# A selective-scan and feed-forward kernel: new ends of the pipeline, du on GpSimd, and a new order of all engines

**Profiler page.** How to read it: one execution, slowest core, us unless ns; L and a number is a source line. 1 busy time by engine, 2 the same in 40 slices (tenths; PEclk the granted TensorE clock), 3 DMA queues, 4 the chain that set the end, 5 groups by cost and what they waited for, 6 DMA issues and landing times.

```text
span 1245.3 us, 18497 instructions
## 1 busy us (share of the span) xinstructions
PE 1041.1 (84%) x4801; PEld 679.3 (55%) x4801; DVE 1075.9 (86%) x972; ACT 1057.9 (85%) x1433; POOL 1026.4 (82%) x1303
## 2 busy tenths in 40 slices
PE   2375899898989989798989989898989989877965
PEld 1144556565656556465656556565656647555533
DVE  0499999999999999999999999999999999999510
ACT  3676789999999998898989899898989899986765
POOL 4575889999999999889798979889798988888432
PEclk9786899999999999999999999999999999999987
DMA  4457474746556564647555474746565574743100
GB/s 139 179 186 232 145 253 141 239 150 228 176 193 210 170 229 157 237 152 224 163 193 199 168 234 150 238 145 217 174 195 195 162 242 146 247 142 139 59 0 18
DMA packets 84735, 219.91 MB, mean 177 GB/s; under 512 B 8945, under 2 KB 34225, under 8 KB 84401
## 3 DMA queue, kind: packets, MB, share of 16 engines
q1 hardware_dynamic: 82928, 216.01, 52.0%
q10 hardware_dynamic: 1728, 3.04, 0.7%
HBM read 213.77 MB, written 5.24 MB: 176 GB/s over the span
## 4 chain that ended last, share of the span: by engine, by line
PE 22%; issue 18%; ACT 18%; POOL 17%; DVE 16%; DMA 6%; SPq 1%; POOLq 1%; ACTq 0%; DVEq 0%
POOL state L627 9%; PE work L1027 8%; DVE ring L809 7%; ACT ring L342 5%; DVE state L820 4%; PE work L1053 4%; PE y L1010 4%; DMA x_in<-in_x 3%; ACT L330 3%; DMA c_wide<-bc_rows 3%; PE work L1105 2%; ACT L499 2%; ACT whole L499 1%; POOL x L724 1%; ACT L514 1%
## 5 line engine op out<-in xcount | busy, mean ns | idle before, releaser
L627 POOL TENSOR_TENSOR state<-du,b_wide 128x1024 f32<-128x1024 f32 x256 | 602.9, 2378 | 20.2 <-DVE du L893 12.5
L809 DVE TENSOR_TENSOR_SCAN ring<-ring,state 128x1024 f32<-128x1024 f32 x256 | 586.5, 2291 | 34.6 <-ACT ring L342 26.2
L342 ACT ACTIVATE ring<-delta,a_neg 128x512 f32<-128x512 f32 x512 | 334.0, 681 | 58.3 <-DVE state L820 48.7
L820 DVE TENSOR_TENSOR state<-ring,c_wide 128x1024 f32<-128x1024 f32 x256 | 311.3, 1216 | 10.5 <-DMA c_wide<-bc_rows 5.1
L1010 PE MATMUL y<-ident,state 128*128 128x128 f32 x2048 | 267.1, 279 | 24.0 <-DVE state L820 23.9
L1010 PEld LDWEIGHTS y<-ident,state 128*128 128x128 f32 x2048 | 239.3, 144 | 79.1 <-issue 35.2
L1027 PE MATMUL work<-hid_a,h 128*128 128x512 f32 x512 | 226.0, 595 | 17.1 <-ACT whole L514 16.9
L330 ACT ACT_TABLE_LOAD x131 | 168.1, 1283 | 19.4 <-DMA skip<-in_skip 17.1
L1027 PEld LDWEIGHTS work<-hid_a,h 128*128 128x128 f32 x512 | 94.8, 190 | 136.9 <-issue 136.5
L755 POOL TENSOR_TENSOR hid_b_lo<-whole,hid_b_hi 128x512 fp32r<-128x512 f32 x64 | 94.6, 1486 | 60.3 <-ACT hid_b_hi L525 28.6
L1105 PE MATMUL work<-xn_t,w_conv 128*128 128x512 f32 x256 | 120.3, 615 | 8.7 <-ACT xn_t L393 7.8
(11 more groups left out here) (127 smaller groups left out, 1487.3 us busy)
## 6 DMA issues: line engine op xcount, KB each, us to landing
c_wide<-bc_rows SPq DMA_DIRECT2D x256, 512.0 KB, 3.9
b_wide<-bc_rows SPq DMA_DIRECT2D x128, 512.0 KB, 5.1
x_in<-in_x SPq DMA_DIRECT2D x16, 256.0 KB, 4.3
x_res<-in_x SPq DMA_DIRECT2D x16, 256.0 KB, 2.8
out<-out_t SPq DMA_DIRECT2D x16, 256.0 KB, 2.5
state<-in_h ACTq DMA_DIRECT2D x1, 1024.0 KB, 5.5
h<-in_h ACTq DMA_DIRECT2D x1, 1024.0 KB, 10.9
bc_rows<-dbl SPq DMA_DIRECT2D x16, 64.0 KB, 1.6
```

Source lines behind the costliest of these rows:

```text
L342: nc.scalar.activation(ring[k % RING][:, j, :], delta[:, s.slot(ahead), c, :], ACT.Exp, scale=a_neg[:, c, n:n + 1]).then_inc(decay_ready, 1)
L627: nc.gpsimd.tensor_tensor(state[:, k % H_SLOTS, :, :], du[:, s.slot(ahead), c:c + 1, :].to_broadcast([P, B_GROUP, SEQ]), b_wide[:, g, :, : ...
L809: nc.vector.tensor_tensor_scan(row, row, state[:, k % H_SLOTS, :, :].rearrange("p j t -> p (j t)"), 0.0, ALU.mult, ALU.add).then_inc(scan_ ...
L820: nc.vector.tensor_tensor(state[:, k % H_SLOTS, :, :], ring[k % RING][:, :, :], c_wide[:, k % C_SLOTS, :, :], ALU.mult).then_inc(prod_read ...
```

**Timings so far.**

| | before |
|---|---|
| time, median of 3 runs | 1245.25 us (1243.65 to 1246.58) |
| the profiled execution: its time, its span | 1247.31 us, 1245.3 us |
| busy: PE, DVE, ACT, POOL | 1041.1 (84%), 1075.9 (86%), 1057.9 (85%), 1026.4 (82%) us |
| granted TensorE clock, mean | 0.962 of full speed |
| ACT table loads written in the program | 131, 1283 ns each |
| costliest: POOL product with B, DVE scan, ACT exp, DVE product with C | 2378 ns x256, 2291 ns x256, 681 ns x512, 1216 ns x256 |

**Computes.**

```python
def mamba(x):                      # x: layernorm of the input
    xz = (layernorm(x) * norm_w + norm_b) @ W_in ; x_ssm, z = split(xz)
    x_conv = silu(causal_conv4(x_ssm) + conv_b)
    dt_low, B, C = split(x_conv @ W_x)
    delta = softplus(dt_low @ W_dt + b_dt)
    # for every t: h = exp(delta*A)*h + delta*B*x_conv ; y = sum(h*C)
    y = (scan(...) + x_conv * D) * silu(z)
    return x + y @ W_out
x = x + layernorm(mamba(layernorm(x)))
h = silu(lin(x', w1)) * lin(x', w2)        # x' = layernorm(x)
h = gelu(lin(h, h1)); h = gelu(lin(h, h2))
x = x + layernorm(lin(h, w3))
```

**Patch.** It has three parts. **Ends.** The initial loads are split into three lists with semaphores of their own, and the weights are loaded by SP after the convolution's weights; the reductions over the weights' low parts stand ahead of DVE's steps; statistics of batch 0 (first norm) and of batch 15 (other norms) are aggregated with bn_aggr on DVE, and batch 0's first normalisation and batch 15's elementwise work of POOL are done by DVE; an exp table is loaded only where exponentials follow; layers start on each quarter of their input. **du.** `delta_u` and `cut_decays` are on POOL, at the end of its step. **Order.** All engines' steps are rearranged; the final addition is two steps behind, not three; the first norm's root takes 12 steps, not 15; PSUM banks are assigned anew.

```diff
-ROOT_STEPS = {"pre": 15, ...}        +ROOT_STEPS = {"pre": 12, ...}
-AHEAD, BEHIND, LOOP_FROM, LOOP_TO = 2, 3, 6, 14
+AHEAD, BEHIND, LOOP_FROM, LOOP_TO = 2, 2, 4, 14
...
@@ SP
+            sp.wait_ge(conv_loaded, CONV_IN)
+            for to, source in weights:
+                sp.dma_start(to, source).then_inc(weights_loaded, 16)
+            for to, source in late:
+                sp.dma_start(to, source).then_inc(late_loaded, 16)
@@ ACT
-            def exp_table():
-                nc.scalar.preload_act_table_set("natural_log_exp_and_others")
+            def exp_table(s, *aheads):
+                if any(s.has(ahead) for ahead in aheads):
+                    nc.scalar.preload_act_table_set("natural_log_exp_and_others")
...
                 decays(s, 0, [0, 1])
-                second_gelus(s, -2, [0, 1])
-                exp_table()
-                decays(s, 0, [2, 3])
+                second_gelus(s, -2, range(1, 4))
+                exp_table(s, 0)
+                decays(s, 0, range(2, 5))
+                result(s, -2)
                 gated_rows(s, -1, [1])
                 normed_rows(s, 1)
-                decays(s, 0, [4, 5])
-                second_gelus(s, -2, [2, 3])
-                exp_table()
+                decays(s, 0, [5])
+                z_silus(s, 1, [0])
+                exp_table(s, 0)
                 decays(s, 0, [6, 7])
...
-                first_gelus(s, -1, [0])
-                exp_table()
-                decays(s, 0, [26])
-                first_gelus_upper(s, -1, [0])
-                decays(s, 0, range(27, 30))
+                first_gelus(s, -1, [0]) ; upper [0] ; first_gelus [1] ; upper [1]
+                exp_table(s, 0)
+                decays(s, 0, range(24, 28))
                 first_gelus(s, -1, [2]) ; upper [2] ; first_gelus [3] ; upper [3]
-                finish(s, -2)
-                exp_table()
+                exp_table(s, 0)
+                decays(s, 0, [28, 29])
+                second_gelus(s, -1, [0])
+                exp_table(s, 0)
                 decays(s, 0, [30, 31])
                 gated_rows(s, 0, [0])
@@ POOL
+                if aggregated:
+                    pool.wait_ge(aggr_done[norm], TT)
+                    pool.sem_inc(done, MOMENT_STEPS)
...
                 inputs(s, 0, [15])
-                lower_first_gelus(s, -1, range(1, 4))
-                both_norms(s, 2)
+                delta_u(s, 1)
+                cut_decays(s, 1)
@@ DVE
                 if s.fixed and s.i == 0:
-                    weights_lower()
                     lower_largest()
-                cut_decays(s, 0)
+                products(s, -1, [14])
                 scans(s, -1, [15])
...
                 deltas(s, 1)
                 products(s, 0, [13])
                 scans(s, 0, [14])
-                delta_u(s, 1)
-                products(s, 0, [14])
...
+            weights_lower()
             all_steps(dve, step)
@@ PE
                     for k in range(HC):
+                        if o == 0:
+                            pe.wait_ge(ready, b * HC + k + 1)
...
                 turn_normed(s, 1, ...)
+                w_gate(s, 1, 0, (xn_ready, 1, 1, 1))
+                w_gate(s, 1, 1, (o1_ready, -1, 1, 1), (zgate_ready, 0, 2, 2))
                 add_skip(s, 0, 0)
-                w_in(s, 1, 0, (o1_ready, -1, 1, 1), (xconv_ready, 0, DC, 1))
+                w_in(s, 1, 0, (zgate_ready, 1, 2, 1))
```

More of the change, by code:

```diff
@@ L54, in slot, with first, last @@
         return (self.odd + ahead) % 2
+def first(s, ahead):
+    return s.fixed and s.i + ahead == 0
+def last(s, ahead):
+    return s.fixed and s.i + ahead == BATCH - 1
 def wait(engine, semaphore, value):
@@ L179, in mamba_ffn @@
         stats_done = {n: sem(f"stats_{n}") for n in norms}
+        aggr_done = {n: sem(f"aggr_{n}") for n in norms}
         rstd_done = {n: sem(f"rstd_{n}") for n in norms}
@@ L218, in mamba_ffn @@
                 (hs1[:, :], hs1_d), (hs2[:, :], hs2_d), (s3[:, :], s3_d)]
-        EARLY, WEIGHTS, LATE = 16 * len(early), 16 * len(weights), 16 * len(late)
+        ROWS_IN, CONV_IN, EARLY, WEIGHTS, LATE = (16 * len(group) for group in (rows, conv, early, weights, late))
         SETUP = 3
@@ L401, in x_conv_silus @@
                 b = s.i + ahead
+                if first(s, ahead):
+                    act.wait_ge(early_loaded, EARLY)
                 for c in chunks:
@@ L568, in step @@
+                exp_table(s, 0)
+                decays(s, 0, [12])
                 copy_x_dbl(s, 1)
-                decays(s, 0, [12])
+                decays(s, 0, [13])
+                upper_rows(s, -1)
+                decays(s, 0, [14])
                 softplus_abs(s, 1, [0])
-                decays(s, 0, range(13, 16))
+                decays(s, 0, [15])
+                gates(s, -1, [0])
                 softplus_relu(s, 1, [0])
+                gates(s, -1, [1])
+                exp_table(s, 0, 1)
@@ L604, in step @@
+                exp_table(s, 0)
                 decays(s, 0, [30, 31])
                 gated_rows(s, 0, [0])
[L607 to L611, removed]
+            for to, source in rows:
+                act.dma_start(to, source).then_inc(rows_loaded, 16)
+            act.wait_ge(rows_loaded, ROWS_IN)
@@ L641, in moments @@
[L641 to L648, removed]
@@ L660, in root @@
                 wait(pool, users, b * TT)
-                moments(norm, b)
+                less = moments(norm, b, last(s, ahead))
                 pool.wait_ge(done, base + 8)
@@ L664, in root @@
                 if norm in shift:
-                    nc.gpsimd.tensor_scalar(shift[norm][:, :], mv[norm][:, :, 0], 0.0, -0.5, ALU.add, ALU.mult).then_inc(done, 1)
+                    nc.gpsimd.tensor_scalar(shift[norm][:, :], mv[norm][:, :, 0], 0.0, less, ALU.add, ALU.mult).then_inc(done, 1)
                     pool.wait_ge(done, base + 10)
@@ L668, in root @@
                 if norm == "x2":
-                    nc.gpsimd.tensor_scalar(nmean_x2[:, :], mv[norm][:, :, 0], 0.0, -0.5, ALU.add, ALU.mult).then_inc(done, 1)
+                    nc.gpsimd.tensor_scalar(nmean_x2[:, :], mv[norm][:, :, 0], 0.0, less, ALU.add, ALU.mult).then_inc(done, 1)
             def pre_root(s, ahead):
@@ L676, in pre_root, with pre_rows @@
                 done, base = rstd_done["pre"], b * ROOT_STEPS["pre"]
+                wait(pool, xh_ready, b * TT)
                 wait(pool, xl_ready, b * TT)
-                moments("pre", b)
-                nc.gpsimd.tensor_scalar(nmean[:, :], mv["pre"][:, :, 0], 0.0, -0.5, ALU.add, ALU.mult).then_inc(done, 1)
-                pool.wait_ge(done, base + 8)
-                nc.gpsimd.tensor_tensor(rstd["pre"][:, :], ve["pre"][:, :], mhalf[:, :], ALU.pow).then_inc(done, 1)
[L682 to L692, removed]
-            def pre_rows(b, to, by, ready):
-                pool.wait_ge(rstd_done["pre"], (b + 1) * ROOT_STEPS["pre"])
+                less = moments("pre", b, first(s, ahead))
+                nc.gpsimd.tensor_scalar(vn[:, :], mv["pre"][:, :, 1], 1.0 + EPS, EPS * EPS, ALU.mult, ALU.add).then_inc(done, 1)
+                nc.gpsimd.tensor_scalar(nmean[:, :], mv["pre"][:, :, 0], 0.0, less, ALU.add, ALU.mult).then_inc(done, 1)
+                pool.wait_ge(done, base + 9)
+                nc.gpsimd.tensor_tensor(r2[:, :], vn[:, :], mhalf[:, :], ALU.pow).then_inc(done, 1)
+                nc.gpsimd.tensor_tensor(rstd["pre"][:, :], ve["pre"][:, :], mhalf[:, :], ALU.pow).then_inc(done, 1)
+            def pre_rows(b, to, by, ready, steps):
+                pool.wait_ge(rstd_done["pre"], b * ROOT_STEPS["pre"] + steps)
                 stand(pool, pool_passed)
@@ L701, in both_norms @@
             def both_norms(s, ahead):
-                if s.has(ahead):
+                if s.has(ahead) and not first(s, ahead):
                     b = s.i + ahead
                     wait(pool, xht_ready, b)
-                    pre_rows(b, xh, r2, xh_ready)
+                    pre_rows(b, xh, r2, xh_ready, 11)
             def outer_norm(s, ahead):
@@ L713, in outer_norm @@
                     wait(pool, o1_ready, b - 1)
-                    pre_rows(b, xl[:, s.slot(ahead)], rstd["pre"], xl_ready)
+                    pre_rows(b, xl[:, s.slot(ahead)], rstd["pre"], xl_ready, 12)
             def add_x(s, ahead):
-                if not s.has(ahead):
+                if not s.has(ahead) or last(s, ahead):
                     return
@@ L744, in add_x2, with delta_u, cut_decays @@
                 nc.gpsimd.tensor_tensor(out_t[:, :, :], out_t[:, :, :], x2[:, s.slot(ahead)], ALU.add).then_inc(out_ready, 1)
+            def delta_u(s, ahead):
+                if not s.has(ahead):
+                    return
+                b, slot = s.i + ahead, s.slot(ahead)
+                pool.wait_ge(summed, b + 1)
+                pool.wait_ge(xconv_ready, (b + 1) * DC)
+                nc.gpsimd.tensor_tensor(du[:, slot, :, :], delta[:, slot, :, :], x_conv[:, slot, :, :], ALU.mult).then_inc(du_ready, 1)
```

(96 more changed lines are left out.)

226 lines of the change are left out of this document (120 added, 106 removed).

**Outcome.** New time over old: 1.0029, so close to no change.

| | before | after |
|---|---|---|
| time, median of 13 runs | 1245.25 us (1242.51 to 1248.41) | 1248.53 us (1245.41 to 1253.3) |
| ratio after / before, 95% interval | | 1.0029 (1.0016 to 1.0042) |
| profiled execution: time, span | 1247.31, 1245.3 us | 1253.3, 1251.4 us |

A forecast was written before the change was run, and what follows sets the result against it. The prediction took the middle of the kernel to be bound by several engines at once (DVE, ACT and POOL). Its terms for middle, start and end summed to 1245 - 6 - 7 - 9 = 1223 us, range 1204 to 1240 us.

The forecast's parts named there:

- The middle: Steady batches: du leaving DVE takes 1.2 us per batch from it; with the new order 0.4 us per batch, 6 us in all.
- That du on GpSimd would stay hidden: Middle: the new POOL chain (du, memset, first product with B) takes 5 us, hidden behind DVE's two queued products and scans.
- The price of the eighth exp table: Middle: ACT gets eight written exp-table loads per batch where it had seven, 1.28 us more.
- The start: Before the first scan: short load lists and earlier weight-maximum reductions, against gate projections ahead and slower du; 7 us less.
- The end: Last 86 us: elementwise work and statistics on DVE, fewer table loads, matmuls starting on input quarters; 9 us less.
- the scaling named in the forecast: End: the last batch's 1.75 us scaling, part of the elementwise work moved from POOL to DVE.
- The way to the other side: Middle: extra table load and later POOL work lengthen each batch by 1.3 us, giving 1250 us; chance of slower 0.08.

**Why the prediction missed.**

The forecast was 1223 us, in a range of 1204 to 1240 us; measured were 1248.53 us, 0.3% slower than the 1245.25 us of before. The main cause: the VectorE (DVE) addition that completes delta reads two inputs from SBUF, and it and a GpSimd operation that reads SBUF hold each other up. The new order leaves GpSimd no pause there, and in six of ten batches the addition waited out one GpSimd operation more, so that it takes a median of 4.18 us where it took 1.97 (1.2 alone). With that addition alone made to read one input from PSUM, at the same place and size (it then leaves out part of softplus), the changed kernel took 1229.9 us, inside the range; the same edit in the kernel before took 3 us off, from 1246.6 to 1243.2 us. TensorE's clock is not the cause: its granted mean in the steady batches was 1.00 of full speed before, 0.98 in the changed kernel and 0.97 in the one that took 1229.9 us.

**The middle: "takes 1.2 us per batch" from DVE, its sum then about 64.6 us, 6 us gained in all. This step failed.** DVE's busy time, averaged over nine steady batches, rose from 66.7 to 67.5 us per batch. (The forecast's 65.84 us came from a window of 69.75 us, about 1 us short of a batch.) The row of du's own duration was read rightly, but the sum took every other DVE duration as fixed. The addition on delta grew by 1.3 us per batch (3.22 against 1.90 us on average over ten batches) and used up what du had left; neighbouring operations also overlapped 0.7 us less. From the first to the last scan the pipeline lost 16 us instead of gaining 6, by far the largest part of the miss. With the one-input addition this stretch took 1102.5 us, 5.6 less than in the kernel before (1108.1), so the forecast's gain of 6 us is there once the hold-up is gone; 2 of these 5.6 us the same edit took off in the kernel before too. The trace of before had the hint: this operation of 128x1024 had a mean of 1846 ns and a minimum of 1200 ns, so its duration depended on something besides its size.

**That du on GpSimd would stay hidden, and the move be worth its 1.2 us: right in the new order.** With du and the cut put back on DVE in the changed kernel, it took 1264.5 us, 16 us more, 1.2 us per batch. In the old order the same move alone made 1296.0 us; by the trace, GpSimd there waits about 3.9 us per batch for the gelus before it gets to du.

**The price of the eighth exp table, 1.28 us per batch of ACT: right in size, and it did not set the pace.** ACT's busy time rose from 64.0 to 65.3 us per batch. In the changed kernel scans waited for ACT only 1.3 us between 280 and 1000 us, where it had been 15.2 us.

**The start, 7 us less: mis-sized.** It measured 1.2 us to the first scan. The shorter lists of loads did work: the convolution weights were multiplied at 8.5 us instead of 17.1, and ScalarE wrote the first normalised rows at 19.1 us instead of 24.2. Of these 5.1 us, 2.8 were left when the addition on delta started (46.3 instead of 49.15 us), behind the gate projections and their table, which now stand ahead of the convolution. The rest went on GpSimd: du of batch 0 stands behind batch 1's root and normalisation, and started at 52.5 us though delta was complete at 47.6. This is read from the timelines alone; no run moved it.

**The end, 9 us less: right as a sum.** From the last scan to the end it took 69.7 us instead of 78.2, 8.5 us less. Of the parts, the scaling named in the forecast gained nothing: 1.89 us on DVE, 1.75 on GpSimd. The dropped table loads are visible: 3 behind the last scan where there had been 19. No run took the parts apart, so how the 8.5 us divide is open, and that they meet the forecast 9 may be partly luck.

**The way to the other side, "the extra table load and the later POOL work sit on the cycle that feeds the scans", 1250 us:** the time was right and the cause was not. ACT and GpSimd did become busier, by 1.3 and 2.3 us per batch, but the scans waited for neither more than before (1.3 us for ACT and 4.0 us for GpSimd between 280 and 1000 us, 15.2 and 5.8 us before). The wait was inside DVE's own operation, where the list of waits doesn't show it; it is booked as busy time.

A second theory, that the changed kernel lost by having 10 instead of 5 products directly behind their own scan per batch (0.21 us each at the median gap), is not borne out as a reason to reorder. With those pairs halved the changed kernel took 1346.8 us, with three of them removed 1302.6 us, and with five added the kernel before took 1280.1 us. Whether the gap costs anything by itself is open: every swap that removed or added it also made some operation come later, and that was worth more.

**What to carry to other kernels.**

Before adding up an engine's work, look at the shortest and longest duration of each operation: one that varies with the same shape may hold a wait that is booked as work, as the addition here did (1.2 to 4.3 us). When GpSimd's pauses are filled, a VectorE operation with two SBUF inputs beside it can pay, here up to 6.5 us for 1.2 us of work; give it an input in PSUM, or a place where GpSimd must wait for its result. In a kernel whose four engines are all busy over nine tenths of a batch, five operations moved back by 1.2 us each cost 2.6%, so orders are tried on the chip as wholes and not argued one swap at a time.

**What the hardware did that was not expected.**

- A held-up VectorE instruction did not always get its turn at the end of the GpSimd instruction that it waited for. With GpSimd's operations back to back it was passed over once in six of ten batches of the changed kernel (4.17 to 4.29 us) and three times in all nine batches of the kernel with three operations moved (6.48 us), against 1.2 us alone; but in the other four of the ten it got in at the first boundary, again with no pause (1.65 to 1.84 us). Where GpSimd paused for a semaphore it got in each time (1.97 to 2.19 us in seven of ten batches of the kernel before). What decides at a boundary without a pause no run here shows.
- It works both ways: GpSimd paid too. Its product behind the addition took 3.39 us instead of 2.37 where the addition got in first. The subtractions of 128x512 took 1476 ns on average in the kernel before and 1278 ns in the one after (280 to 1000 us), while one set of normalisations of 128x128 went from 450 to 688 ns: one in four took 1.4 us, beside DVE's other operation with two SBUF inputs, the last step of the series inside softplus.
- A product right behind the scan that it reads started 0.03 or about 0.13 us after the scan's end in the records (22 and 20 of 51, kernel before; what decides between the two is not known); with an independent operation between them each neighbour started 0.08 to 0.09 us before the end of the one ahead.
